# Graph attention on one core: the eight-head sum as three adds, masks for five tiles, masked sums four tiles behind

## The edit

The sum of eight heads, one reduction over a strided view, becomes three in-place adds: four heads to four (384 elements per partition), two to two (192), one to one (96). They run one, two and three tiles behind the multiplication, each counted by a semaphore of its own. The masks are built for five tiles by one pair of instructions instead of two tiles. The masked sums and their eviction run four tiles behind the projections instead of two. ScalarE may write a product buffer's upper half again once the first add has read it.

```diff
@@ -722,6 +722,7 @@
 
 
     V = H * D
+    LAG, MASKS = 4, ET // 2
     with Stage(nc, f"aggr{l}") as st:
         sb, pair, bank, sem, sems = st.sb, st.pair, st.bank, st.sem, st.sems
         xT = pair("xT", [D, COLS])
@@ -742,6 +743,7 @@
             sem(n) for n in ("masks_ready", "alpha_ready", "src_done", "dst_done", "src_prod", "dst_prod",
                              "part_ready", "sums_done", "out_evac"))
         pool_go, index_ready, blank, sp_go = (sem(n) for n in ("pool_go", "index_ready", "blank", "sp_go"))
+        halved, quartered = sem("halved"), sem("quartered")
         block = st.enter_context(nc.Block())
 
         @block.sync
@@ -755,7 +757,7 @@
                 wait(sp, dst_done, (c - 1) * ET)
                 sp.sem_inc(sp_go, 1)
                 sp.dma_start(xT[b][:, :], K.pairT[l][c]).then_inc(loaded[b], 16)
-                wait(sp, masks_ready, (c - 1) * (ET // 2))
+                wait(sp, masks_ready, (c - 1) * (ET // MASKS))
                 sp.sem_inc(sp_go, 1)
                 sp.dma_start(dst_row[b][:, :, :].rearrange("p j e -> p (j e)"),
                              bc(K.dst_rows[c].unsqueeze(0), [P, EDGES_C])).then_inc(row_loaded[b], 16)
@@ -798,21 +800,33 @@
         def _(dve):
             nc.vector.memset(out_row[1][:, ET - 1, :], 0.0).then_inc(blank, 1)
 
-            def add_heads(c, b, j):
+            def halve(c, b, j):
                 q = place(b, j)
                 wait(dve, src_prod, c * ET + (j + 1))
                 wait(dve, dst_prod, c * ET + (j + 1))
+                nc.vector.tensor_tensor(prod[q][:, 0:H, :], prod[q][:, 0:H, :], prod[q][:, H:2 * H, :],
+                                        ALU.add).then_inc(halved, 1)
+
+            def quarter(c, b, j):
+                q = place(b, j)
+                wait(dve, halved, c * ET + (j + 1))
+                nc.vector.tensor_tensor(prod[q][:, 0:2, :], prod[q][:, 0:2, :], prod[q][:, 2:H, :],
+                                        ALU.add).then_inc(quartered, 1)
+
+            def last_pair(c, b, j):
+                q = place(b, j)
+                wait(dve, quartered, c * ET + (j + 1))
                 wait(dve, sums_done, c * ET + (j - 3))
-                nc.vector.tensor_reduce(part[q][:, :], prod[q][:, :, :].rearrange("p k f -> p f k"),
-                                        AX.X, ALU.add).then_inc(part_ready, 1)
+                nc.vector.tensor_tensor(part[q][:, :], prod[q][:, 0, :], prod[q][:, 1, :],
+                                        ALU.add).then_inc(part_ready, 1)
 
             def masks(c, b, j):
 
-                rows, at = dst_row[b][:, j:j + 2, :], bass.ds(c * ET + j, 2)
-                nc.vector.tensor_tensor(same[b][:, j:j + 2, :], rows,
-                                        bc(K.dst_f[:, at].unsqueeze(2), [P, 2, P]), ALU.is_equal)
-                nc.vector.tensor_tensor(carry[b][:, j:j + 2, :], rows,
-                                        bc(K.prev_last[:, at].unsqueeze(2), [P, 2, P]), ALU.is_equal).then_inc(masks_ready, 1)
+                rows, at = dst_row[b][:, j:j + MASKS, :], bass.ds(c * ET + j, MASKS)
+                nc.vector.tensor_tensor(same[b][:, j:j + MASKS, :], rows,
+                                        bc(K.dst_f[:, at].unsqueeze(2), [P, MASKS, P]), ALU.is_equal)
+                nc.vector.tensor_tensor(carry[b][:, j:j + MASKS, :], rows,
+                                        bc(K.prev_last[:, at].unsqueeze(2), [P, MASKS, P]), ALU.is_equal).then_inc(masks_ready, 1)
 
             def body(c, b, i):
                 wait(dve, src_prod, (c - 1) * ET)
@@ -825,17 +839,25 @@
                     wait(dve, part_ready, c * ET + (j - 3))
                     nc.vector.tensor_tensor(prod[q][:, 0:H, :], src_v[s][0:P, 0:V].rearrange("p (h f) -> p h f", h=H),
                                             bc(alpha[b][:, 0:H, j].unsqueeze(2), [P, H, D]), ALU.mult).then_inc(src_prod, 1)
-                    if j or not first(c):
-                        add_heads(*earlier(c, b, j, 1))
+                    if j >= 1 or not first(c):
+                        halve(*earlier(c, b, j, 1))
+                    if j >= 2 or not first(c):
+                        quarter(*earlier(c, b, j, 2))
+                    if j >= 3 or not first(c):
+                        last_pair(*earlier(c, b, j, 3))
                     if j == 0:
                         wait(dve, row_loaded[b], i * 16 + 16)
                         wait(dve, sums_done, (c - 1) * ET)
-                    if j % 2 == 0:
+                    if j % MASKS == 0:
                         masks(c, b, j)
 
             dve.wait_ge(blank, 1)
             over_chunks(dve, body)
-            add_heads(CHUNKS - 1, 1, ET - 1)
+            halve(CHUNKS - 1, 1, ET - 1)
+            for j in (ET - 2, ET - 1):
+                quarter(CHUNKS - 1, 1, j)
+            for j in (ET - 3, ET - 2, ET - 1):
+                last_pair(CHUNKS - 1, 1, j)
 
         @block.scalar
         def _(act):
@@ -851,25 +873,25 @@
                 for j in range(ET):
                     s, q = j % 2, place(b, j)
                     wait(act, dst_done, c * ET + (j + 1))
-                    wait(act, part_ready, c * ET + (j - 3))
+                    wait(act, halved, c * ET + (j - 3))
                     for h in range(H):
                         last = nc.scalar.activation(prod[q][:, H + h, :], dst_v[s][0:P, h * D:(h + 1) * D], ACT.Copy,
                                                     scale=alpha[b][:, H + h, j:j + 1])
                     last.then_inc(dst_prod, 1)
-                    if j >= 2 or not first(c):
-                        out(*earlier(c, b, j, 2), i)
+                    if j >= LAG or not first(c):
+                        out(*earlier(c, b, j, LAG), i)
 
             act.wait_ge(blank, 1)
             over_chunks(act, body)
-            for j in (ET - 2, ET - 1):
+            for j in range(ET - LAG, ET):
                 out(CHUNKS - 1, 1, j, None)
 
         @block.tensor
         def _(pe):
             def run_sums(c, b, j):
                 s, q = j % 2, place(b, j)
-                if j % 2 == 0:
-                    wait(pe, masks_ready, c * (ET // 2) + (j // 2 + 1))
+                if j % MASKS == 0:
+                    wait(pe, masks_ready, c * (ET // MASKS) + (j // MASKS + 1))
                 wait(pe, part_ready, c * ET + (j + 1))
                 wait(pe, out_evac, c * ET + (j - 1))
                 nc.tensor.matmul(sums[s][0:P, 0:D], lhsT=same[b][:, j, :], rhs=part[q][:, :], start=True, stop=False)
@@ -888,12 +910,12 @@
                     wait(pe, dst_prod, c * ET + (j - 1))
                     nc.tensor.matmul(dst_v[s][0:P, 0:V], lhsT=xT[b][:, (ET + j) * P:(ET + j + 1) * P], rhs=K.w[l][:, :],
                                      start=True, stop=True).then_inc(dst_done, 1)
-                    if j >= 2 or not first(c):
-                        run_sums(*earlier(c, b, j, 2))
+                    if j >= LAG or not first(c):
+                        run_sums(*earlier(c, b, j, LAG))
 
             pe.wait_ge(blank, 1)
             over_chunks(pe, body)
-            for j in (ET - 2, ET - 1):
+            for j in range(ET - LAG, ET):
                 run_sums(CHUNKS - 1, 1, j)
```

## What the kernel has to compute

```python
N, D, H, E = 50000, 96, 4, 25000
def gat_layer(x, src, dst, W, a_src, a_dst, b):       # src, dst: 25,000 edges sorted by dst, and 50,000 self loops
    h = (x @ W).reshape(N, H, D)
    e = leaky_relu(einsum('nhd,hd->nh', h, a_src)[src] + einsum('nhd,hd->nh', h, a_dst)[dst], 0.2)
    p = exp(e - segment_max(e, dst, N)[dst])
    alpha = p / (segment_sum(p, dst, N)[dst] + 1e-16)
    return segment_sum(h[src] * alpha[:, :, None], dst, N).mean(axis=1) + b
def gat(x, ...):                                      # two layers
    for l in range(2):
        out = gat_layer(x, src, dst, W[l], att_src[l], att_dst[l], bias[l])
        x = relu(batch_norm(out) * gamma[l] + beta[l]) + x
    return x
def gin(h, ...):
    aggr = segment_sum(h[src] + edge_attr, dst, N)
    return (1 + eps) * h + relu(aggr @ W1 + b1) @ W2 + b2
x = x + gat(relu(layernorm(x)), ...)
x = x + gin(relu(layernorm(x)), ...)
```

## Where the time went without the edit

| | |
|---|---|
| median of 3 runs | 3567.46 us (3563.42 to 3582.25) |
| profiled execution | 3567.02 us, span 3565.0 us |
| VectorE busy over the span | 2400.5 us (67%) |
| TensorE matmul busy | 2296.9 us (64%) |
| GpSimd busy | 2143.1 us (60%) |
| ScalarE busy | 1386.7 us (39%) |
| VectorE in 350 us inside the first aggregation | busy 346.63 us |
| TensorE in the same 350 us | busy 303.58 us, granted clock 1.00 |

### Profiler output for the unedited kernel

How to read it: one execution, slowest core, us unless ns; L and a number is a source line. 1 busy time by engine, 2 the same in 40 slices (tenths; PEclk the granted TensorE clock), 3 DMA queues, 4 the chain that set the end, 5 groups by cost and what they waited for, 6 DMA issues and landing times. The chain is left out here.

```text
span 3565.0 us, 49697 instructions
## 1 busy us (share of the span) xinstructions
PE 2296.9 (64%) x12774; PEld 1789.7 (50%) x12774; DVE 2400.5 (67%) x5295; ACT 1386.7 (39%) x3737; POOL 2143.1 (60%) x1609
## 2 busy tenths in 40 slices
PE   0466666527888855778762888875433332798995
PEld 0465555524455545767761454444433332676763
DVE  3655566568999963222227999987576775788883
ACT  0222222214555512444431555540444442556662
POOL 2777777504666615756610666650888884288887
PEclk9766666658999987766765999999666665788886
DMA  2566677603444478999971444438887774887761
GB/s 59 154 182 180 179 185 193 186 11 101 112 111 110 109 188 204 285 274 283 283 220 37 109 110 110 112 88 215 199 204 192 188 202 127 195 192 175 182 163 33
DMA packets 200904, 574.22 MB, mean 161 GB/s; under 512 B 110035, under 2 KB 117428, under 8 KB 181626
## 3 DMA queue, kind: packets, MB, share of 16 engines
q1 hardware_dynamic: 109078, 509.46, 52.5%
q0 software_dynamic: 89600, 62.77, 9.0%
q10 hardware_dynamic: 2148, 1.08, 0.2%
HBM read 366.48 MB, written 211.20 MB: 162 GB/s over the span
## 5 line engine op out<-in xcount | busy, mean ns | idle before, releaser
L784 POOL DMA_INDIRECT out_rows<-aggr_out_row,aggr_index x400 | 537.8, 1345 | 371.1 <-issue 240.1
L806 DVE TENSOR_REDUCE aggr_part<-aggr_prod 125x96 f32<-125x768 f32 x400 | 585.6, 1465 | 0.1
L856 ACT ACTIVATE aggr_prod<-aggr_dst_v,aggr_alpha_c 125x96 f32<-125x96 f32 x1600 | 414.7, 342 | 394.9 <-PE aggr_dst_v L889 342.9
L454 POOL DMA_INDIRECT first_pairs<-in_x,first_index x400 | 484.7, 1212 | 134.9 <-issue 115.4
L886 PE MATMUL aggr_src_v<-all_w_heads,aggr_xT 96*125 96x384 f32 x800 | 338.2, 504 | 16.7 <-DMA aggr_xT<-pairT 16.6
L1399 POOL DMA_INDIRECT out<-edges_final,edges_index x200 | 298.8, 1494 | 76.7 <-issue 69.0
L1052 POOL DMA_INDIRECT second_row_edge<-out_rows,second_index x200 | 287.8, 1439 | 73.7 <-issue 54.6
L1194 POOL DMA_INDIRECT nodes_src_row<-out_rows,nodes_index x200 | 286.6, 1433 | 73.7 <-issue 55.9
L889 PE MATMUL aggr_dst_v<-all_w_heads,aggr_xT 96*125 96x384 f32 x800 | 325.4, 489 | 0.0
L875 PEld LDWEIGHTS aggr_sums<-aggr_part,aggr_same 125*125 125x125 f32 x800 | 117.6, 186 | 339.5 <-issue 213.7
L1220 PE MATMUL nodes_turned<-all_eye,nodes_row 125*96 125x125 f32 x400 | 84.4, 404 | 295.2 <-DMA nodes_row<-out_rows 291.5
(11 more groups left out here) (230 smaller groups left out, 5673.6 us busy)
## 6 DMA issues: line engine op xcount, KB each, us to landing
aggr_xT<-pairT SPq DMA_DIRECT2D x40, 937.5 KB
norm_row<-out_rows SPq DMA_DIRECT2D x40, 840.0 KB
aggr_dst_row<-in_dst SPq DMA_DIRECT2D x40, 610.4 KB
h0T<-first_normT_node SPq DMA_DIRECT2D x20, 937.5 KB, 9.5
pairT<-first_normT_edge SPq DMA_DIRECT2D x20, 937.5 KB, 13.3
second_resT_node<-h0T SPq DMA_DIRECT2D x20, 937.5 KB
second_resT_edge<-pairT SPq DMA_DIRECT2D x20, 937.5 KB
x1T<-second_resT_node SPq DMA_DIRECT2D x20, 937.5 KB, 19.4
```

The source lines that it names most:

```text
L454: pool.indirect_dma_start(pairs[b][:, j, :], None, A["x"], bass.IndirectOffsetOnAxis(index[b][:, j:j + 1], 0)).then_inc(gathered[b], 16)
L784: pool.indirect_dma_start(K.out[l][:, :], bass.IndirectOffsetOnAxis(index[b][:, j:j + 1], 0), out_row[b][:, j, :], None, bounds_check=N - ...
L806: nc.vector.tensor_reduce(part[q][:, :], prod[q][:, :, :].rearrange("p k f -> p f k"), AX.X, ALU.add).then_inc(part_ready, 1)
L856: last = nc.scalar.activation(prod[q][:, H + h, :], dst_v[s][0:P, h * D:(h + 1) * D], ACT.Copy, scale=alpha[b][:, H + h, j:j + 1])
```

## Forecast, written ahead of the run

VectorE, at about 1.94 us per tile, was taken to bound the aggregation, TensorE close behind at 1.85; taking 1.95 instead of 2.21 over 400 tiles removes 104 us from 3567, giving 3463 us (3420 to 3515).

## Timing with the edit

New time over old: 1.0505, so slower.

The changed kernel is slower: a median of 3817.31 us (3728.97 to 3908.31, ten runs) against 3573.36 us (ten runs) for the kernel before; the ratio is 1.0505, 95% interval 1.045 to 1.0559.

A forecast was written before the change was run, and what follows sets the result against it.

The forecast's parts named there:

- VectorE sets the pace: In the aggregation, TensorE finishes its work on a tile earlier and waits for VectorE's reduced tile; a tile costs 2.21 us.
- the three adds cost 0.94 us per tile instead of 1.39: On VectorE, start to start, adds of 384, 192 and 96 elements cost 0.48 + 0.28 + 0.18 us, replacing the reduction.
- The one new wait of VectorE for itself: Next multiplication waits for the last add to release a product buffer: 0.21 us, 0.27 with lost overlap, 0.22 averaged over tiles.
- TensorE would bound the loop at about 1.85 us per tile: In the new aggregation loop, both masked sums (0.51) and projections (0.67 each) all but bound it, against VectorE's 1.94 us.
- masks in lumps of five cost it short stalls: TensorE stalls briefly in the aggregation when VectorE builds masks for five tiles; no separate size given, 1.95 us per tile taken.
- 1.95 was taken: Forecast time per aggregation tile in us, down from 2.21, over 400 tiles.
- The rival in the prediction: In the aggregation, all four VectorE operations wait for their own engine's semaphores: 0.86 us more, 2.80 per tile; called unlikely.

## Looking back

### Why the prediction was wrong

The forecast was 3463 us (3420 to 3515), a gain of 104 us; the measured change is a loss, ratio 1.0505 (1.045 to 1.0559). The main cause is TensorE's clock: at the start of a chunk TensorE stands still for about 2 us, the granted clock falls from 1.00 to 0.50 and may stay there, and a tile then costs 3.40 us instead of about 2.2 before the change. In the profiled execution the first aggregation ran at 0.50 from 901 us to its end, the second from 2181 us; some 336 tiles at 1.2 us more make about 400 us, and the spans differ by 397.

- That VectorE sets the pace and that the three adds cost 0.94 us per tile instead of 1.39 was right while the clock was at 1.00. They took 549, 351 and 252 ns; back to back each gives up about 0.08 us, so about 0.91 us. The Trainium skill, "VectorE: DVE Perf Modes", section "The TRN2 errata", gives (N + 151) / 0.96 ns for a float32 addition of N elements, by which 557, 357 and 257 ns would be the estimate; these traces agree within about 2%.
- The one new wait of VectorE for itself, put at 0.21 us, is about 0.11 where it is seen (the last add ends at 1019.81, the multiplication starts at 1019.92, in the kernel with the loads ahead of the store).
- That TensorE would bound the loop at about 1.85 us per tile holds only at full clock, and its own work there is less: between two stalls of the changed kernel a tile took 1.72 us (projections starting at 866.97 and 868.69 us). With the changed kernel's loads issued ahead of the store, its one alteration, the kernel took 3427 us, ratio 0.9592 (0.9546 to 0.9638), 1.84 us per tile at a granted clock of 1.00, with TensorE busy 38.7 of 40 us and VectorE 37.7: a gain of about 145 us, where 104 was forecast.
- The step that failed: "masks in lumps of five cost it short stalls", with each stall priced at its own length and the clock taken for 1.00, as in the kernel before. The length was nearly right: while the clock held, a chunk with a stall of 1.93 us took 20.0 us from the end of the last stall to the end of this one (880.92 to 900.93), 2.0 us per tile where 1.95 was taken, against 22.2 us per chunk before. Over 40 chunks that would still be some 90 us gained, an estimate from these times. What was put at nothing is what a stall can do to the clock: some 400 us in the profiled execution.
- That the gap and not the load does it is shown from both sides. Removing the gap, by issuing the loads ahead of the store, kept the clock at 1.00 (3427 us). Filling it with three useless projections per chunk made the kernel faster than the change alone, 3540 us (ratio to the kernel before 0.9882, 0.9796 to 0.9967), though TensorE had more to do. 1.8 us of useless work per chunk on VectorE, with the rows early, brought the gap and the low clock back and made the 3427 us kernel take 3942. With masks for two tiles instead of five the gaps stayed and the kernel took 3661.
- The origin of the stalls was missed because the prediction followed the engines and not the queue. A lag of four tiles delays the eviction of a chunk's last tile, the store waits for that eviction, and the next loads stand behind the store in the same queue; the tiles having become shorter as well, the rows were asked for 10.5 us after their issue, where 18.8 us lay between before, and took 11.7.
- The rival in the prediction, every operation of VectorE waiting for its own semaphores (3803 us), came near the measured time by accident: in the trace the adds follow each other without a wait, and the multiplication starts about 0.1 us after the last add.

On the clock, the Trainium skill, "TensorE: Matmul & The Clock Gate", section "What's actually happening", says that the throttled state is the default and that activity releases it. The falls agree with it: within the loops of the six profiled executions each followed a gap of TensorE of 1.5 us or more (among them 1.93, 1.86, 2.15, 2.40, 2.19 and 2.43 us). The long stay at 0.50 with TensorE recorded busy 20.00 of 20 us does not follow from it as stated there. Nor did every such gap bring a fall: the kernel before held 1.00 through one of 2.64 us, and the kernel with masks for two tiles through one of 2.48 us.

Not settled: what decides whether a gap of some 2 us makes the clock fall, and what brings it back, after some 4 us in one place and not for 500 us in another. Nor was the lag of four tiles tried with the old reduction, or the adds with the old lag, so the share of the lag in the lateness of the rows, beside that of the shorter tiles, is read from the times of issue and use alone.

### What to carry to other kernels

When a change makes the limiting engine faster, list what was in time only because that engine was slow, loads in a shared in-order queue above all, and compare the time from issue to use before and after. When TensorE becomes the limit, look at the granted clock by windows: a stall of two microseconds can cost far more than its length, here most of a stage at half clock. And when a lag is lengthened, look for whatever waits for the last item of that lag; moving the loads ahead of the store was worth about 9% here (0.9592 of the time before against 1.0505).

### What was not expected of the hardware

At 0.50 the loop of projections and masked sums kept TensorE recorded busy 20.00 of 20 us for some 500 us, and the clock did not rise. It rose while three extra projections ran back to back (at about 1195 us in the kernel with the filled gap), and, in the kernel with masks for two tiles, at about 2126 us in the midst of the same tiles as before and after; in the changed kernel one fall, at about 860 us, was over after some 4 us of the same tiles. A low clock also hides its cause: at 3.40 us per tile VectorE and the rows are in time again, so the profile of the slow stretch (920 to 1430 us) shows no gap at all, and only the moment of the fall does.
